# Two attention layers in one program, and two tokens per partition column in the tables of the last layer

## What was changed

Retention's and cross attention's programs are handed out as functions of an engine, cross attention's as generators that yield after each step. `attention_layers` runs both in one block: from retention's step 32 on, each engine's step of retention is followed by a step of cross attention. Cross attention's constants are loaded at step 8; its x comes back from the first layer's stored output. Tiles that retention has finished with are used again by cross attention (`room`), guarded by waits.

In the last layer a pick of two neighbouring tokens shares the partitions: tokens of one parity on partitions 0 to 63, of the other on 64 to 127. `hot_x` and the `hot_y` comparison have half the elements; `hot_y` is then multiplied twice, with the high part and with the rest of the weight, and the product is two matmuls over 64 rows per token that add up in the bank. Both banks are filled in one go for 32 tokens.

```diff
+def attention_layers(nc, mem, bank, ident_in, x_in, x_mid, x_out, w_first, w_second, nb):
+    OPEN_LOADS, OPEN = 8, GROUPS * nb
+    first, of_first = retention_layer(nc, mem, bank, ident_in, x_in, x_mid, w_first, nb)
+    second, of_second = cross_attention_layer(nc, mem, bank, of_first, x_out, w_second, nb)
+    def both(name, engine):
+        steps = second[name](engine)
+        def beside(s):
+            if name == "sync":
+                if s == OPEN_LOADS:
+                    next(steps)
+                if (b := of_first["end_of"](s - 1)) is not None and b < of_second["held"]:
+                    of_second["take_x"](engine, b)
+            if s > OPEN or (s == OPEN and name != "sync"):
+                next(steps)
+        first[name](engine, beside)
+        for _ in steps:
+            pass
...
     def first_bank(U, r):
-        return bank[(8 * U + r) % RING]
+        return ring[(8 * U + r) % RING]
...
-    sums, work = bank[6], bank[7]
+    ring, work, sums = bank[0:4] + bank[6:8], bank[4], bank[5]
...
+            if U == 0:
+                before["far_taken"](pe)
+            if U == 1:
+                before["chunks_taken"](pe)
...
+            if U == 0:
+                before["results_taken"](pe)
...
-    hot_x, hot_y = sb("hot_x", [NSLOT, CH, P], F16), sb("hot_y", [NSLOT, CH, COLS], F16)
+    hot_x, hot_y = sb("hot_x", [NSLOT, CH // 2, P], F16), sb("hot_y", [NSLOT, 2, CH // 2, COLS], F16)
+    same_y = sb("same_y", [NSLOT, CH // 2, COLS], F16)
...
-                    dve.wait_ge(weights_mm, 2 * (g - NSLOT + 1))
-                wide_x, wide_y = [P, CH, P // 4, 4], [P, CH, COLS // 4, 4]
+                    dve.wait_ge(weights_mm, g - NSLOT + 1)
+                wide_x, wide_y = [P, CH // 2, P // 4, 4], [P, CH // 2, COLS // 4, 4]
...
-                dve.tensor_tensor(hy, four(1, wide_y), pattern(iota_y, wide_y), ALU.is_equal)
-                dve.tensor_tensor(hot_x[:, slot].rearrange("p s (c e) -> p s c e", e=4), four(0, wide_x),
-                                  pattern(iota_x, wide_x), ALU.is_equal)
-                dve.drain()
-                dve.tensor_tensor(hy, hy, four(2, wide_y), ALU.mult).then_inc(hot_ready, 1)
+                dve.tensor_tensor(fours(same_y[:, slot]), four(1, wide_y), pattern(iota_y, wide_y), ALU.is_equal)
+                dve.tensor_tensor(fours(hot_x[:, slot]), four(0, wide_x), pattern(iota_x, wide_x), ALU.is_equal)
                 dve.drain()
+                for k in range(2):
+                    last = dve.tensor_tensor(fours(hot_y[:, slot, k]), fours(same_y[:, slot]), four(2 + k, wide_y), ALU.mult)
+                last.then_inc(hot_ready, 1)
...
-                g = act_w[:, n % 2, :, k * 16:k * 16 + 16]
-                dve.tensor_tensor(g, bank[5 + k % 2][:].rearrange("p (s j) -> p j s", j=COLS), g, ALU.mult)\
-                    .then_inc(weighted, 1)
+                for par in range(2):
+                    of = act_w[:, n % 2, :, k * CH:k * CH + CH].rearrange("p j (s two) -> p j s two", two=2)[:, :, :, par]
+                    dve.tensor_tensor(of, bank[5 + par][:].rearrange("p (s j) -> p j s", j=COLS), of, ALU.mult)\
+                        .then_inc(weighted, 1)
...
-            def weights(u):
-                if u % 2 == 0:
-                    pe.wait_ge(hot_ready, u // 2 + 1)
-                if u >= 2:
-                    pe.wait_ge(weighted, u - 1)
-                slot = u // 2 % NSLOT
-                for s in range(16):
-                    at = u % 2 * 16 + s
-                    last = pe.matmul(bank[5 + u % 2][:, s * COLS:s * COLS + COLS], hot_x[:, slot, at],
-                                     hot_y[:, slot, at], start=True, stop=True)
+            def weights(g):
+                pe.wait_ge(hot_ready, g + 1)
+                if g >= 1:
+                    pe.wait_ge(weighted, 2 * g)
+                slot = g % NSLOT
+                for s in range(CH // 2):
+                    for k in range(2):
+                        for par in range(2):
+                            own = slice(PICKS * par, PICKS * par + PICKS)
+                            last = pe.matmul(bank[5 + par][:, s * COLS:s * COLS + COLS], hot_x[own, slot, s],
+                                             hot_y[own, slot, k, s], start=k == 0, stop=k == 1)
                 last.then_inc(weights_mm, 1)
...
-                for k in range(3):
-                    last = pe.transpose(bank[2][:, k * P:k * P + P], picks[:, T % 2, k].rearrange("p a n -> p (a n)"),
-                                        ident[:])
+                for k in range(4):
+                    for par in range(2):
+                        last = pe.matmul(bank[2][PICKS * par:PICKS * par + PICKS, PICKS * k:PICKS * k + PICKS],
+                                         picks[:, T % 2, k], ident[:].rearrange("p (n two) -> p n two", two=2)[:, :, par],
+                                         start=True, stop=True)
                 last.then_inc(picks_turned, 1)
...
-LAYERS = (("ret", retention_layer), ("xat", cross_attention_layer), ("mix", channel_mix_layer),
-          ("rel", relative_attention_layer), ("mls", mlstm_layer), ("per", peer_layer))
+LAYERS = (("mix", channel_mix_layer), ("rel", relative_attention_layer), ("mls", mlstm_layer), ("per", peer_layer))
```

More of the change, by code:

```diff
@@ L1 @@
+import math
 from contextlib import ExitStack
@@ L646, in cross_attention_layer, with sync @@
-def cross_attention_layer(nc, mem, bank, ident_in, x_in, x_out, w, nb):
+    def sync(sp, beside):
+        sp.dma_start(xin[:, 0], batch_of(x_in, 0)).then_inc(x_loaded[0], 16)
+        load_all(sp, loaded, loads)
+        for b in range(1, XS):
+            sp.dma_start(xin[:, b], batch_of(x_in, b)).then_inc(x_loaded[b], 16)
+        load_all(sp, late, late_loads)
+        for s in STEPS:
+            if (b := out_of(s - 1)) is not None and b + XS < nb:
+                sp.wait_ge(xx_ready, b + 1)
+                sp.dma_start(xin[:, b % XS], batch_of(x_in, b + XS)).then_inc(x_loaded[b % XS], 16)
+            if (b := end_of(s)) is not None:
+                sp.wait_ge(y_ready, b + 1)
+                sp.dma_start(batch_of(x_out, b), yout[:, b % 2]).then_inc(stored[b % 2], 16)
+            beside(s)
@@ new lines, in scalar, with silu_of @@
+    def scalar(act, beside):
+        act.wait_ge(loaded, 16 * len(loads))
+        act.wait_ge(consts, 1)
+        def silu_of(b, c):
+            m = b * HC + c
+            act.wait_ge(uv_mm, m + 1)
+            if m >= 2:
+                act.wait_ge(h_ready, m - 1)
+            nc.scalar.activation(su[:, m % 2, :], ring[CHUNK_RING[c]][:, 0:256], ACT.Silu,
+                                 bias=bu[:, c:c + 1]).then_inc(su_ready, 1)
+        for s in STEPS:
+            if (b := spread_of(s)) is not None:
+                act.wait_ge(cen_ready, b + 1)
+                nc.scalar.activation(sq[:, b % 2], cen[:, b % 2], ACT.Square).then_inc(sq_ready, 1)
+            if (U := unit(s)) is not None:
+                for r in range(4):
+                    act.wait_ge(probs_ready, 4 * U + r + 1)
+                    nc.scalar.activation(probs[:, U % 2, r, P:256], bank[r][:, P:256], ACT.Copy)\
+                        .then_inc(far_ready, 1)
+            if (b := out_of(s)) is not None:
+                act.wait_ge(gT_mm, b + 1)
+                if b >= 2:
+                    act.wait_ge(o_mm, b - 1)
+                nc.scalar.activation(gT[:, b % 2], tiles(ring[1]), ACT.Copy).then_inc(gT_ready, 1)
+            if (b := up_of(s)) is not None:
+                silu_of(b, 0)
+                silu_of(b, 1)
+            if (b := up_rest_of(s)) is not None:
+                silu_of(b, 4)
+                silu_of(b, 5)
+            if (U := unit(s)) is not None:
+                b = U // GROUPS
+                act.wait_ge(ret_mm, U + 1)
+                if b >= 2 and U % GROUPS == 0:
+                    act.wait_ge(rU_turned, TT * (b - 1))
+                nc.scalar.activation(rU[:, b % 2, U % GROUPS], tiles(sums)[:, U % 2], ACT.Copy)\
+                    .then_inc(rU_ready, 1)
+            if (b := up_of(s)) is not None:
+                silu_of(b, 2)
+                silu_of(b, 3)
+            if (b := qk_of(s)) is not None:
+                act.wait_ge(q_mm, b + 1)
+                if b >= 2:
+                    act.wait_ge(s_mm, HEADS * (b - 1))
+                for par in range(2):
+                    for c in range(DC):
+                        last = nc.scalar.activation(qT[:, b % 2, par, c, :], tiles(ring[2])[:, c, :],
+                                                    ACT.Identity, bias=bq_own[:, par, c:c + 1],
+                                                    scale=own[:, par:par + 1])
+                last.then_inc(q_ready, 1)
+                act.wait_ge(k_mm, b + 1)
+                for c in range(DC):
+                    last = nc.scalar.activation(kT[:, b % 2, c, :], tiles(ring[0])[:, c, :], ACT.Identity,
+                                                bias=bk[:, c:c + 1])
```

(236 more changed lines are left out.)

1125 lines of the change are left out of this document (445 added, 680 removed).

## The program it belongs to

```python
x = _layernorm(x + _L0_attn_ref(x, ...))            # retention, 16 heads, gate, and a SwiGLU of 3 x 2 x 128 and more
x = _layernorm(x + _L0_xattn_ref(x, ctx, ctx, ...)) # softmax cross attention, 16 heads
x = _layernorm(x + _L0_ffn_ref(x, ...))
x = _layernorm(x + _L1_attn_ref(x, ...))
x = _layernorm(x + _L1_xattn_ref(x, ctx, ctx, ...))
x = _layernorm(x + _L1_ffn_ref(x, ...))             # product-key experts
```

```python
scores, pk = jax.lax.top_k(all_scores, TOPK)
indices = jnp.take_along_axis(all_indices, pk, axis=-1)
wd = down_embed[indices]
wu = up_embed[indices]
h = jnp.einsum('bnd,bnhkd->bnhk', x, wd)
h = gelu_new(h)
h = jax.nn.softmax(scores, axis=-1) * h
out = jnp.einsum('bnhk,bnhkd->bnd', h, wu)
```

## Where the time went without the edit

| what | value |
|---|---|
| time, median of 3 | 1991.87 us (1991.72 to 1996.26) |
| profiled execution | 1994.97 us, span 1993.2 us |
| granted TensorE clock, mean | 0.907 |
| 300 to 350 us (end of retention) | PE busy 35.53 us, DVE 19.18, ACT 6.45, clock 0.76 |
| 350 to 400 us (the seam) | PE busy 24.47 us, DVE 10.29, ACT 5.38, clock 0.74 |
| 400 to 450 us (cross attention opens) | PE busy 38.17 us, DVE 19.75, ACT 14.68, clock 0.78 |
| 450 to 500 us | PE busy 47.92 us, DVE 26.87, ACT 29.06, clock 1.00 |
| 1500 to 1600 us (last layer) | PE busy 94.65 us, DVE 95.03, ACT 24.70, clock 1.00 |
| `hot_x` comparison, 1400 to 1900 us | 126.2 us in 52 |
| `hot_y` comparison and its product with the weights, 1400 to 1900 us | 39.0 and 36.0 us in 52 each |

### Its profile

The page is one execution under the profiler, slowest core; times in us unless marked ns, Lnnn a source line. Parts: engine busy times, 40 slices in busy tenths (PEclk is TensorE's granted clock), DMA queues, the critical chain, the costliest instruction groups (busy, mean ns, idle before and its releaser), DMA issues. The chain is left out here.

```text
span 1993.2 us, 34055 instructions
## 1 busy us (share of the span) xinstructions
PE 1650.3 (83%) x12486; PEld 1289.0 (65%) x12486; DVE 1282.7 (64%) x3849; ACT 680.2 (34%) x1440; POOL 276.3 (14%) x240
## 2 busy tenths in 40 slices
PE   5799897479995958888888759588899998999987
PEld 4577675356663736666666547476687777777766
DVE  3555653235552735565556527737999999999995
ACT  3332331126553525555555423104222222222210
POOL 1444343100000010000000003400000100100000
PEclk9899997779998978899999976599899999999999
DMA  3000000200000259889788550152000000000000
GB/s 115 6 12 12 17 6 6 81 17 23 23 13 30 79 191 316 293 290 321 285 303 288 200 139 17 40 225 85 1 1 12 12 1 12 12 1 12 1 7 11
DMA packets 96739, 175.16 MB, mean 88 GB/s; under 512 B 16064, under 2 KB 81088, under 8 KB 91840
## 3 DMA queue, kind: packets, MB, share of 16 engines
q1 hardware_dynamic: 96576, 172.99, 25.0%
HBM read 93.14 MB, written 79.69 MB: 87 GB/s over the span
## 5 line engine op out<-in xcount | busy, mean ns | idle before, releaser
L2595 PE MATMUL bank<-per_up,per_act_w 128*128 128x256 f32 x1024 | 246.7, 386 | 21.6 <-DVE per_yout L2486 11.9
L95 PE MATMUL bank<-per_xT,per_down 128*128 128x256 f32 x1024 | 255.5, 395 | 2.3 <-ACT per_xT L2293 1.6
L2595 PEld LDWEIGHTS bank<-per_up,per_act_w 128*128 128x128 f32 x1024 | 194.9, 193 | 52.3 <-DVE per_act_w L2476 26.4
L95 PEld LDWEIGHTS bank<-per_xT,per_down 128*128 128x128 f32 x1024 | 188.4, 193 | 25.3 <-issue 2.7
L2300 ACT ACTIVATE per_act_w<-bank 128x512 f32<-128x512 f32 x128 | 76.2, 597 | 352.4 <-PE bank L95 307.2
L2465 DVE TENSOR_TENSOR per_hot_x<-per_picksT,per_iota_x 128x4096 f16<-128x4096 f16 x64 | 155.8, 2434 | 0.0
L1492 DVE CUSTOM_DVE_ANT_0 rel_summed<-bank,rel_bias 128x256 f32<-128x256 f32 x256 | 93.0, 421 | 58.6 <-PE bank L1606 45.4
L1407 ACT ACTIVATE rel_probs<-rel_summed,rel_low 128x256 f32<-128x256 f32 x256 | 114.1, 518 | 8.7 <-DVE rel_low L1492 8.7
L95 PE MATMUL bank<-ret_x2T,ret_w_in 128*128 128x256 f32 x384 | 98.0, 415 | 15.3 <-DVE ret_x2T L437 15.3
L2582 PEld LDWEIGHTS bank<-per_hot_y,per_hot_x 128*128 128x128 f16 x2048 | 68.7, 96 | 61.9 <-issue 49.1
L870 DVE TENSOR_REDUCE xat_mx<-bank 128x2 f32<-128x512 f32 x128 | 79.5, 683 | 44.9 <-PE bank L914 44.8
(11 more groups left out here) (358 smaller groups left out, 3219.3 us busy)
## 6 DMA issues: line engine op xcount, KB each, us to landing
rel_qr_rows<-rel_qr SPq DMA_DIRECT2D x32, 1024.0 KB, 6.8
rel_p_rows<-rel_probs SPq DMA_DIRECT2D x32, 1024.0 KB, 5.1
rel_bias<-rel_qr_rows SPq DMA_DIRECT2D x64, 384.0 KB, 4.3
rel_by_dist<-rel_p_rows SPq DMA_DIRECT2D x64, 384.0 KB, 4.7
per_down<-in_per_down SPq DMA_DIRECT2D x1, 4096.0 KB, 24.9
per_up<-in_per_up SPq DMA_DIRECT2D x1, 4096.0 KB, 12.7
ret_xin<-in_x SPq DMA_DIRECT2D x8, 256.0 KB, 2.8
x_after_ret<-ret_yout SPq DMA_DIRECT2D x8, 256.0 KB, 2.1
```

What stands on the lines that cost most here:

```text
L95: last = pe.matmul(dst, wt[:, c], src[:, c, :], start=c == 0, stop=c == DC - 1)
L2595: last = pe.matmul(tiles(bank[7])[:, t, :], act_w[:, n % 2, k, t * P:t * P + P], up[:, k, :], start=k == 0, stop=k == COLS - 1)
```

## Expected

It took the seam as bound by chains between engines and the last layer by the vector engine. Sum: 1991.9 - 42 (seam) - 26 (last layer) = 1924 us; it predicted 1926 us, range 1898 to 1965.

## Timing with the edit

Run time went down by 4.0%.

The kernel takes 1909.92 us (median of 4 runs, 1907.71 to 1911.80) against 1991.80 us before: a ratio of 0.960, 95% interval 0.9578 to 0.9623, so 82 us less. The forecast was 1926 us. The two profiled executions span 1993.2 and 1909.2 us, 84.0 us apart. Where these lie is read from two marks that both traces have. The third layer's first turn of x starts at 601.1 us, it was 646.8 us: 46 us come from the seam. The last layer's small products start at 1332.7 us and the program ends at 1909.2 us, 576.5 us; before it was 1380.9 to 1993.2 us, 612.3 us: 36 us come from there. Some 2 us more lie between the marks.

What follows compares the result with a forecast made beforehand.

Steps and rivals of the forecast that it cites:

- The seam: Retention's tail and cross attention's opening: 130 us, bound by chains between engines, estimated at 88 us, 42 us less.
- the 19 us wait for the constants: Between retention and cross attention the matrix engine stands still for 19 us; loading constants far ahead makes it vanish.
- the clock should rise: At retention's tail and cross attention's opening, the granted clock of 0.74 to 0.76 should rise; no time given.
- The last layer: Vector engine 95% busy ends the waits; its saving counts only down to the matrix engine's need; 26 us taken.
- The bound of 44 us: Last layer: the matrix engine's waits allow at most 0.69 us per block, 44 us over 64 blocks.
- half of the 36 us of waits: Last layer: of 36 us the matrix engine waited in 500 us, half was for weighted activations.
- VectorE's saving per block: Last layer: halved large table and smaller comparison together save the vector engine about 1.6 us per block.
- The large comparison: Last layer's large table: 2.43 us per 32 tokens, estimated at 1.2 us with half the elements.
- the smaller comparison: Last layer: the vector engine's smaller comparison was to take 0.37 us less per block.
- The two halves: Last layer's doubled small products: two halves of the partitions should run at the same time, as 32-row products do.
- The strongest rival: Halves do not overlap, 32 more products per block at 35 ns cost 72 us, seam gives 15: 2005 us; slower 0.06.
- The prediction's 101 ns: Evidence for overlapping halves: 32-row products take 101 ns each for 256 columns, against 227 ns for 128 rows.

## Afterwards

### Why the prediction was right, and which term was too small

**The main cause** is two limits lifted, each at its own place. At the seam of retention and cross attention (46 of the 84 us between the two profiled spans), TensorE waited in turn for chains of other engines and for constants; in the last layer (36 us), VectorE was the limit, and the change made its tables smaller until TensorE was. With the merged seam alone and the last layer of before, the kernel took 1947.95 us; with the merged seam and a last layer in which only half of the large table was compared anew and the products on TensorE stayed as they were, it took 1894.71 us and TensorE was busy 300.00 of 300 us. That shows VectorE as the last layer's limit without the new products having a part in it. The new products do not add to the gain: with them a block of 32 tokens takes 9.12 us in the steady part, with the old ones 8.88 us, and the whole layer 576.5 and 566.9 us.

**The seam: right in direction and in total, partly by luck.** The prediction took 130 us for retention's tail and cross attention's opening and 88 us after, 42 us less; for how much of the opening would fit into the tail's holes it had no row. Measured between the same turns of x: 130.4 and 86.2 us, 44 us less. It said that the 19 us wait for the constants would vanish, and it did: with the constants early and both layers in one program, but the steps one after the other, cross attention's first matmul came 18 us sooner, the stretch took 106.1 us and the kernel 1938.13 us. The steps side by side gave the other 20 us of the stretch.

The total hides two misses that offset each other. The prediction said that the clock should rise, but gave it no term of the sum. It rose from 0.75 to 0.90 over that stretch, and the same 365 matmuls then kept TensorE busy 69.7 us in place of 83.7: 14 of the 44 us. TensorE's idle time fell by 30 us only, where the forecast wanted all 42 us from the wait and the overlap. The two levels of the clock are 1.2 and 2.4 GHz; before, TensorE had stood still for 19 us between the layers, and the 44 us of the opening that followed had a mean granted clock of 0.69. Without that pause, steps still one after the other, the opening's 38 us had 0.88.

**The last layer: right in mechanism, too small in size.** The prediction said that VectorE's saving counts down to TensorE's need and no further, that at most 44 us of TensorE's waits could be won, and it took 26 us, some 60%, for which it had no row. The layer gave 36 us. In the steady part the waits went nearly all: TensorE waited 6.1 us in 500 us where it had waited 36 us, and only 0.3 us of that in the last 450 of the 500 us, since VectorE, at 262.75 of 300 us, now has room. The bound of 44 us was low too: it came from the steady part, and with the layer's start and end TensorE had waited 55 us; after, it waited 16 us. So the term was 10 us too small, and the share of 60% behind it was a guess. The 10 us and 4 us at the seam, together 14 us, are the way from the sum, 1924 us, to the measured 1909.92 us; the forecast of 1926 us stood 2 us above its own sum. The 4 us are within what one execution can place.

The prediction also put half of the 36 us of waits down to the weighted activations, the 18.2 us before the small products. The products that follow waited another 6.7 us for them, so it was 24.9 us. The sum does not use this share.

**VectorE's saving per block: one part over-counted.** The large comparison went from 2284 to 1218 ns (medians), as the estimate of 1.2 us had it:

```profile
L2465 DVE TENSOR_TENSOR per_hot_x<-per_picksT,per_iota_x x64: 2277/2284/3358, 1377.7 to 1963.8; 128x4096 f16<-128x4096 f16 x64
```

```profile
L2522 DVE TENSOR_TENSOR per_hot_x<-per_picksT,per_iota_x x64: 1210/1218/2289, 1328.5 to 1878.8; 128x2048 f16<-128x2048 f16 x64
```

For the smaller comparison 0.37 us were counted, the half of its mean. It went from 681 to 425 ns only, and the product with the weights went from one of 693 ns to two of 424 ns, so table and product together saved about 0.1 us, and the whole saving was some 1.2 us per block where 1.6 were forecast. This cost nothing, since VectorE had room to spare.

**The two halves: right, and it decided the sign of the last layer's gain.** The strongest rival was that the products on the two halves of the partitions would not overlap and the doubled products would cost 72 us, at 35 ns each. They did overlap: 64 of them take 0.89 us from start to start, 14 ns each. With the same products ordered one half after the other they took 25 ns each and the kernel 1952.13 us, 42 us more, which undoes the last layer's whole gain. The order also decides whether neighbours write one bank or two, so the runs show that alternating is what counts, but not whether it counts for the halves or for the banks. The rival's price of 35 ns was too high as well: it was the busy time of the group over its count, 0.55 us for a run of 16, where the next work starts 0.40 us after the run does, 25 ns each. The prediction's 101 ns for a product on 32 rows was read the same way, in 3 us with a granted clock of 0.66; at full clock sixteen of them take 1.07 us from start to start (407.02 to 408.09 us before), 67 ns each. The Trainium skill (TensorE: Matmul & The Clock Gate, section The mechanism) says that a weight load overlaps with matmuls in flight only when its row group is another one; the two orders here, 14 ns with another half next and 25 ns with the same, agree with it, though they do not part loads from products.

**Its limits.** VectorE's work given back in full, with both comparisons done twice, led to 1977.23 us and 33.0 us of waits of TensorE on the weighted activations in 500 us. That is more than the last layer had gained, as two comparisons over half the elements cost more than one over all. The run shows what limits the layer when VectorE has this much work, and it does not measure the gain.

### What to carry to other kernels

When two engines both look 95% busy, read from the waits which one ends them, and relieve that one by no more than the other can use: here VectorE's 9.1 us of work per block stood against the 8.9 us that TensorE takes when nothing holds it up, and some 1 us less was enough to fill TensorE. When the relief is paid for with more and smaller matmuls, count what they cost the engine that is the limit from then on (0.24 us per block here), order them so that neighbours lie on different halves of the partitions and in different banks, and read the price from start to start in a timeline, not from a group's busy time. At a seam between two programs, price the constants, the chains and the clock apart, since the clock's part (14 of 44 us here) is paid by every matmul until it has risen, and no count of waits shows it.

### What was not expected of the hardware

Small products that alternate between the two halves of the partitions, and between two banks, can start closer together than on one half alone: 32 columns of 16-bit data on 128 rows start every 25 ns (16 in 0.40 to 0.41 us), on one half of 64 rows every 25 ns, on two halves in turn by instruction every 14 ns. The Trainium skill (TensorE: Matmul & The Clock Gate, section Wait — 56ns, not 53.3ns?) says that start to start never falls below about 25 ns however few the columns. Two of the three orders here agree with it; the alternating one, at 14 ns, does not, and the measurement decides.

The 16-bit comparisons of VectorE become much slower beside one operation of GpSimd, and not beside another. Three places of the timeline of the kernel after: one where GpSimd multiplies large tiles beside them, one where it works on a tile of two columns, and one where the multiplications have just ended (they began at 1596.74 us and took 2.55 us for the two):

```profile
1558.02 2.68 POOL L2338 TENSOR_TENSOR per_sim<-per_sim,per_best_i 128x512 f32<-128x512 f32 x2 [31.96 <-DVE per_sim L2472]
1558.04 1.54 DVE L2521 TENSOR_TENSOR per_same_y<-per_picksT,per_iota_y 128x512 f16<-128x512 f16 x1
1559.50 2.28 DVE L2522 TENSOR_TENSOR per_hot_x<-per_picksT,per_iota_x 128x2048 f16<-128x2048 f16 x1
...
1591.07 0.42 DVE L2521 TENSOR_TENSOR per_same_y<-per_picksT,per_iota_y 128x512 f16<-128x512 f16 x1
1591.24 0.80 POOL L2332 TENSOR_TENSOR per_rs<-per_ve,per_half 128x2 f32<-128x2 f32 x1 [30.53 <-DVE per_ve L136]
1591.40 1.22 DVE L2522 TENSOR_TENSOR per_hot_x<-per_picksT,per_iota_x 128x2048 f16<-128x2048 f16 x1
...
1599.36 0.41 DVE L2521 TENSOR_TENSOR per_same_y<-per_picksT,per_iota_y 128x512 f16<-128x512 f16 x1
1599.69 1.21 DVE L2522 TENSOR_TENSOR per_hot_x<-per_picksT,per_iota_x 128x2048 f16<-128x2048 f16 x1
```

The same two comparisons take 1.54 and 2.28 us beside GpSimd's large multiplications, 0.42 and 1.22 us beside its small operation, 0.41 and 1.21 us alone. All nine places where the large multiplications run beside them show the first pair of times. This is why the mean of the large comparison is 1353 ns where its median is 1218 ns. Whether the two share something or wait for one another was not tried.
